# First patches ahead of the interpolation, normed rows transposed singly, a softplus part behind the image norm

### What is the reference?

```python
def tokens(x):
    outs = [level(x, idx, W, b, p) for idx, W, b, p in levels]       # patches 1, 2, 4 wide
    outs = [outs[0]] + [interp_linear(o, n_tokens) for o in outs[1:]]
    return concatenate(outs, axis=-1) @ Wf.T + bf

h = concatenate([tokens(x), txt], axis=1)                            # (4, 384, 192)

def attn(x):                                                          # on layernorm(h)
    x_branch, z = split(x @ in_proj_w.T, 2)
    u = silu(causal_conv4(x_branch) + conv_b)
    dt = softplus(u @ dt_w.T + dt_b)
    Bv, Cv = u @ B_w.T, u @ C_w.T
    ...                                                               # scan over 384 positions, 16 states
    y = (y + D_param * u) * silu(z)
    return layernorm(y @ out_w.T + x) * ln_g + ln_b

h = h + attn(layernorm(h))
h = h + experts(layernorm(h))                                         # top 2 of 8
```

### What does the change do?

In TensorE's list the first patch transposes go ahead of the interpolation, which is made in two halves, one before the fine level and one before the fused tokens, where fillers stood; two groups of fillers go and two become one filler shorter. The normed rows are transposed one by one, each as soon as it is ready, in all three chunks. ScalarE makes the text's last square ahead of the copy of the transposed patches. VectorE does three factors of the text's softplus where it did all, the fourth behind the norm of the first image chunk, and the last two operations behind the copy of the transposed rows' high part.

```diff
@@ -434,7 +434,7 @@
 
         RUNS = [(2 * P + K - 1, L), (0, P), (P, 2 * P + K - 1)]
         NORMS = [(0, 2), (0, 0), (0, 1), (1, 0), (2, 0), (1, 1), (2, 1), (1, 2), (2, 2)]
-        WARM = {"input weights": 10, "coarse levels": 2, "router rows": 2, "fine level": 2, "fused tokens": 2, "normed rows": 7, "convolution": 2,
+        WARM = {"input weights": 10, "coarse levels": 2, "router rows": 2, "normed rows": 6, "convolution": 1,
                 "first step": 10, "last rows": 11, "slots": 23, "first tile": 4}
         STEPS = NJ * S
 
@@ -666,7 +666,7 @@
             pool.wait_ge(ld_mix, 16 * N_MIX)
             def add_shift(n):
 
-                pool.wait_ge(xn_ready, n + 1)
+                pool.wait_ge(xn_ready, NB * (n + 1))
                 nc.gpsimd.tensor_tensor(h_tok[:, JS[n], :, :], h_tok[:, JS[n], :, :],
                                         ln_gb[:, 1:2, :].to_broadcast([P, NB, C]), ALU.add).then_inc(hb_rdy, 1)
 
@@ -674,7 +674,7 @@
 
                 if n == 0:
                     if s == 4:
-                        pool.wait_ge(xn_ready, 3)
+                        pool.wait_ge(xn_ready, 3 * NB)
                     elif s == 7:
                         pool.wait_ge(conv_step, 8 * 3)
                     elif s == 11:
@@ -839,7 +839,7 @@
                 nc.tensor.matmul(ps[0:EMB, patch_bank(jt)[1], :], w0T, t0[:, 512 * jt:512 * jt + 512],
                                  start=True, stop=True).then_inc(fine_ps, 1)
 
-            def interpolated(jt):
+            def interpolated(jt, halves=(0, 1)):
 
                 pe.wait_ge(coarse_sb, 7)
                 if jt == 0:
@@ -849,7 +849,7 @@
                 else:
                     pe.wait_ge(patch_sb, 2)
                     pe.wait_ge(fine_sb, 2)
-                for h in range(2):
+                for h in halves:
                     nc.tensor.matmul(ps[:, patch_bank(jt)[2] + h, 0:2 * C], i12[:, P * jt:P * jt + P],
                                      z12[:, 2 * C * h:2 * C * h + 2 * C], start=True, stop=False, skip_group_check=True)
 
@@ -861,21 +861,20 @@
                 mm.then_inc(fused_ps, 1)
 
             def norm_transposes(n):
-                pe.wait_ge(xn_ready, n + 1)
                 j, (a, b64) = JS[n], xt_bank(n)
                 if n == 1:
                     pe.wait_ge(coarse_sb, 7)
                 if n == 2:
                     pe.wait_ge(fused_sb, 2)
                 for b in range(NB):
-                    mm = nc.tensor.transpose(ps[:, a, P * b:P * b + P], xn[:, j, b, 0:P], ident)
-                mm.then_inc(xt_ps, 1)
-                for i in range(2):
-                    for pair in range(2):
-                        hb = CB * pair
-                        mm = nc.tensor.matmul(ps[hb:hb + CB, b64, P * i:P * i + P], xn[:, j, 2 * pair + i, P:C], ident,
-                                              start=True, stop=True)
-                mm.then_inc(xt_ps, 1)
+                    pe.wait_ge(xn_ready, NB * n + b + 1)
+                    low = nc.tensor.transpose(ps[:, a, P * b:P * b + P], xn[:, j, b, 0:P], ident)
+                    pair, i = divmod(b, 2)
+                    hb = CB * pair
+                    high = nc.tensor.matmul(ps[hb:hb + CB, b64, P * i:P * i + P], xn[:, j, b, P:C], ident,
+                                            start=True, stop=True)
+                low.then_inc(xt_ps, 1)
+                high.then_inc(xt_ps, 1)
 
             def project(xz, n, out_low, high_bank, at):
 
@@ -966,11 +965,10 @@
             coarse_rows()
             keep_warm(WARM["router rows"], 0)
             first_rows()
-            interpolated(0)
             patch_transposes(0)
-            keep_warm(WARM["fine level"], 7)
+            interpolated(0, (0,))
             fine_level(0)
-            keep_warm(WARM["fused tokens"], 7)
+            interpolated(0, (1,))
             fused_tokens(0)
             keep_warm(WARM["normed rows"], 0)
             norm_transposes(1)
@@ -1438,8 +1436,8 @@
             squares_of(0, 1, 3)
             patch_order(0)
             first_rows()
+            squares_of(0, 3, 4)
             patches_transposed(0)
-            squares_of(0, 3, 4)
             fine_level(0)
             load_table(ACT.Sqrt)
             fused_tokens(0)
@@ -1715,8 +1713,7 @@
                 j = JS[n]
                 inverse()
                 for b in range(NB):
-                    ins = normalise(0, xn[:, j, b, 0:C], h_tok[:, j, b, :], NB * j + b)
-                ins.then_inc(xn_ready, 1)
+                    normalise(0, xn[:, j, b, 0:C], h_tok[:, j, b, :], NB * j + b).then_inc(xn_ready, 1)
 
             def linear(n, g):
 
@@ -1755,21 +1752,31 @@
                 dve.wait_ge(split_step, 5 * n + 4)
                 v.tensor_copy(part, low).then_inc(split_step, 1)
 
-            def softplus(n):
+            def factors(n, start, stop):
 
                 lo, hi = RUNS[n]
-                e, poly, dtu = dt3[:, :, lo:hi], y3[:, :, lo:hi], dtu3[:, :, lo:hi]
-                for i, (_, b) in enumerate(LOG1P_PAIRS):
+                e, poly = dt3[:, :, lo:hi], y3[:, :, lo:hi]
+                for i in range(start, stop):
+                    b = LOG1P_PAIRS[i][1]
                     dve.wait_ge(square_rdy, 4 * n + i + 1)
                     if i:
                         dve.wait_ge(log_step, 4 * n + i)
                     v.scalar_tensor_tensor(poly, packed(squares[i], n, 6), b, e if i == 0 else poly,
                                            ALU.add, ALU.mult).then_inc(log_step, 1)
+
+            def time_steps(n):
+
+                lo, hi = RUNS[n]
+                e, poly, dtu = dt3[:, :, lo:hi], y3[:, :, lo:hi], dtu3[:, :, lo:hi]
                 dve.wait_ge(log_step, 4 * n + 4)
                 dve.wait_ge(linear_rdy, 2 * n + 2)
                 v.scalar_tensor_tensor(e, poly, LOG1P_SCALE, dtu, ALU.mult, ALU.add).then_inc(dt_rdy, 1)
                 dve.wait_ge(dt_rdy, n + 1)
                 v.tensor_tensor(dtu, e, u3[:, :, lo:hi], ALU.mult).then_inc(dtu_rdy, 1)
+
+            def softplus(n):
+                factors(n, 0, len(LOG1P_PAIRS))
+                time_steps(n)
 
             input_means(0)
             input_norm(0)
@@ -1781,14 +1788,16 @@
             linear(0, 0)
             linear(0, 1)
             split(0)
-            softplus(0)
+            factors(0, 0, 3)
             dve.wait_ge(a_exp, 1)
             v.tensor_scalar(a_neg[:, :, :], a_neg[:, :, :], -1.0, None, ALU.mult).then_inc(a_exp, 1)
             input_means(1)
             dve.wait_ge(fused_sb, 1)
             input_norm(1)
+            factors(0, 3, 4)
             dve.wait_ge(xt_ps, 4)
             v.tensor_copy(xt_b[:, :], ps[:, xt_bank(1)[1], 0:2 * P]).then_inc(xt_ready, 1)
+            time_steps(0)
             convolution(1)
             linear(1, 0)
             split(1)
```

### Where does the old version spend its time?

How to read it: one execution, slowest core, us unless ns; L and a number is a source line. 1 busy time by engine, 2 the same in 40 slices (tenths; PEclk the granted TensorE clock), 3 DMA queues, 4 the chain that set the end, 5 groups by cost and what they waited for, 6 DMA issues and landing times.

```text
span 425.8 us, 7188 instructions
## 1 busy us (share of the span) xinstructions
PE 374.5 (88%) x2279; PEld 281.9 (66%) x2279; DVE 291.1 (68%) x573; ACT 201.2 (47%) x517; POOL 233.6 (55%) x168
## 2 busy tenths in 40 slices
PE   3899999979997995779968799999999999999970
PEld 3475657645564562445634487699999999999960
DVE  4705548999899998997999697565456654466500
ACT  1256556675843556644547114053555434554340
POOL 5877740664527763756637203436566566665521
PEclk9979899999989996999979999599999999999995
DMA  7400004345345874686866551512323223233224
GB/s 205 87 9 12 9 5 118 98 116 133 107 150 139 242 247 142 167 273 207 265 198 186 144 228 38 159 21 39 56 37 46 47 37 49 43 43 44 35 28 120
DMA packets 37148, 46.11 MB, mean 108 GB/s; under 512 B 8513, under 2 KB 26114, under 8 KB 36546
## 3 DMA queue, kind: packets, MB, share of 16 engines
q1 hardware_dynamic: 29122, 38.74, 31.3%
q0 software_dynamic: 7328, 6.79, 11.2%
q10 hardware_dynamic: 672, 0.27, 0.2%
HBM read 39.89 MB, written 7.06 MB: 110 GB/s over the span
## 4 chain that ended last, share of the span: by engine, by line
PE 59%; DVE 18%; ACT 6%; POOL 5%; DMA 5%; issue 3%; SPq 2%; POOLq 0%; DVEq 0%; ACTq 0%
PE ps L1222 14%; PE ps L1198 11%; PE ps L1209 6%; DVE w_all L1821 5%; PE ps L1022 4%; DMA w_all<-bc_dram 3%; PE ps L1070 3%; POOL w_all L655 3%; POOL w_all L706 3%; DVE ps L1813 2%; PE ps L952 2%; PE ps L1024 2%; PE ps L1184 2%; DVE stats L1647 1%; DVE h_tok L1868 1%
## 5 line engine op out<-in xcount | busy, mean ns | idle before, releaser
L706 POOL TENSOR_TENSOR w_all<-w_all 128x768 f32<-128x768 f32 x47 | 78.8, 1680 | 79.2 <-DVE w_all L1821 33.5
L740 POOL DMA_INDIRECT sum_dram<-dtu_cm,tok_row x31 | 53.8, 1734 | 52.6 <-ACT dtu_cm L1603 22.4
L1022 PE MATMUL ps<-w_all,cst 128*128 128x512 f32 x96 | 55.6, 663 | 22.7 <-POOL w_all L706 22.2
L1821 DVE TENSOR_TENSOR_SCAN w_all<-decay,ps 128x780 f32<-128x780 f32 x40 | 71.1, 1779 | 2.1 <-POOL w_all L706 0.8
L2062 DVE COPY y_cm<-w_all 128x1158 f32 x15 | 13.1, 876 | 50.0 <-ACT z_cm L1589 49.2
L720 POOL DMA_INDIRECT dt_cm<-x_dram,tok_in x31 | 33.8, 1089 | 15.6 <-issue 8.5
L1603 ACT ACTIVATE dtu_cm<-ps,gate_q 128x192 f32<-128x192 f32 x31 | 13.0, 420 | 59.6 <-PE ps L1222 50.6
L1022 PEld LDWEIGHTS ps<-w_all,cst 128*128 128x128 f32 x96 | 16.6, 199 | 35.2 <-POOL w_all L706 30.3
L1813 DVE TENSOR_TENSOR ps<-dtu_cm,ps 128x768 f32<-128x768 f32 x40 | 37.9, 948 | 2.7 <-ACT ps L1502 2.5
L952 PE MATMUL ps<-cst 128*128 128x256 f32 x126 | 33.5, 423 | 6.5 <-DMA cst<-in_cst 6.5
L655 POOL DMA_INDIRECT w_all<-pix_rows,gidx x32 | 32.0, 1002 | 9.8 <-issue 9.8
(11 more groups left out here) (272 smaller groups left out, 737.4 us busy)
## 6 DMA issues: line engine op xcount, KB each, us to landing
w_all<-bc_dram SPq DMA_DIRECT2D x48, 256.0 KB, 3.6
w_all<-bc_dram SPq DMA_DIRECT2D x96, 64.0 KB, 3.7
w_all<-in_w_all SPq DMA_DIRECT2D x20, 289.0 KB, 4.4
w_all<-in_w_all SPq DMA_DIRECT2D x3, 1156.0 KB, 9.0
b_wide_sb<-bc_dram SPq DMA_DIRECT2D x8, 256.0 KB, 3.7
sum_dram<-h_tok SPq DMA_DIRECT2D x3, 384.0 KB, 5.0
out<-sum_dram SPq DMA_DIRECT2D x4, 288.0 KB, 3.6
b_wide_sb<-bc_dram SPq DMA_DIRECT2D x16, 64.0 KB, 3.9
```

The source lines that it names most:

```text
L706: nc.gpsimd.tensor_tensor(segments(hcs[at % 2]), inner(states[at % 2]), segments(c_sb[at % RING]), ALU.mult).then_inc(hc_rdy, 1)
L740: pool.indirect_dma_start(sum_dram, bass.IndirectOffsetOnAxis(ap=tok_row[:, i:i + 1].bitcast(U32), axis=0), y_out[:, i % NX, :], None, com ...
L1022: nc.tensor.matmul(sums[:, 0:4 * P], ident, hcs[at % 2][:, 0:4 * P], start=False, stop=at % S == S - 1, skip_group_check=True)
L1821: v.tensor_tensor_scan(states[p], fade, drive, 0.0, ALU.mult, ALU.add).then_inc(scanned, 1)
```

### How fast was the old version?

| | |
|---|---|
| median of three runs | 425.56 us (423.59 to 429.73) |
| profiled execution | 427.58 us, span 425.8 us |
| mean granted TensorE clock | 0.94 |
| TensorE matmuls busy | 374.5 us, 88% |
| VectorE busy | 291.1 us, 68% |
| ScalarE busy | 201.2 us, 47% |
| GpSimd busy | 233.6 us, 55% |
| chain that ended last | PE 59%, DVE 18%, ACT 6%, POOL 5%, DMA 5% |

### What was predicted before the run?

The prediction took a nearly gapless TensorE chain, with fillers holding the fine level, to bound the stretch before the scan; 1.8 + 0.3 + 0.4 = 2.5 us off 425.6 gave 423.1 us, 8 in 10 between 420.2 and 426.4.

### What happened to the run time?

New time over old: 1.0122, so slower.

The changed kernel takes 429.7 us, the median of four executions (427.04 to 430.57), beside 425.12 us for four of the kernel before. The ratio is 1.0122, with a 95% interval of 1.0071 to 1.0173: it is slower, by about 1.2%. The ratios here leave out executions far above the fastest of their kernel, while the medians hold all, so the two need not agree to the last tenth.

What follows compares the result with a forecast made beforehand.

Steps and rivals of the forecast that it cites:

- 1.8 us from the patch transposes going first: Before the fine level: half the interpolation covers ScalarE's patch copy, fillers go, fine level starts near 44.4 instead of 46.2 us.
- 0.3 us between fine level and fused tokens: On TensorE between these two stages: the interpolation's other half stands in place of fillers, saving 0.3 us more.
- 0.4 us from single transposes: After the last normed row: single transposes hide behind VectorE except about 0.3 us; of 0.9 us some 0.4 comes through.
- VectorE's moved softplus parts were free: Ahead of the convolution: the two operations after the last softplus factor fit in VectorE's 2.56 us wait and cost nothing.
- fourth factor: On VectorE between the norm and its copy for the projection: the last softplus factor, 0.94 us, cuts the transposes' gain.
- The scan passed the shift on: At the scan's start, when text and first image chunk are ready: the 2.5 us sum is passed on whole.
- the way to the other side: On TensorE: with fewer fillers the low clock may last into the projections, 5.7 us of matmuls and more, ending near 428 us.

### Why was the prediction wrong?

The forecast was 423.1 us, 2.5 us faster, as a sum of three savings on the way to the scan: 1.8 us from the patch transposes going first, 0.3 us between fine level and fused tokens, 0.4 us from single transposes of the normed rows. The kernel came out at 429.7 us, about 1.2% slower (ratio 1.0122, 1.0071 to 1.0173).

**The main cause.** TensorE ran at half its clock from about 42 to 55 us, through the whole path from the patches to the transposes of the normed rows. With the patch transposes first, TensorE has nothing to do behind the router rows until the gathered patches land: in the profiled execution it stood still for 2.62 us, and the matmuls that used to fill the places between the stages were gone. Then the fine level took 1.90 us instead of about 1.07, the fused tokens 2.56 instead of 1.32, and twelve filler matmuls 4.88 us. With ten unread matmuls put between the router rows and the patch transposes, and nothing else, the clock stayed at 1.00 in the profiled execution and the kernel took 422.5 us instead of 429.7 (medians; as ratios to the kernel before 1.0007, 0.995 to 1.0065, instead of 1.0122). That is the number that shows that the loss hangs on the low clock; which part of the change brings it on is not shown. The scan of the profiled execution began at 77.4 us; in an execution of the kernel before that took 421.44 us it began at 72.1, and 71.1 with the wait filled.

The Trainium skill, TensorE: Matmul & The Clock Gate, in its section on HAM oscillation, tells of a kernel whose waits for DMA drop the clock, so that each next burst of matmuls starts slow. The trace after is like it, with a wait of 2.62 us for gathered patches, shorter than the waits told of there, and a clock of 0.50 behind it. But in five of the seven traces with a fall TensorE had no wait ahead of it, among them the changed kernel with its fillers put back.

**The step that failed first: 1.8 us from the transposes going first.** The fine level did start when forecast, at 44.24 us against a forecast of 44.4, but by chance: TensorE came there 3 us earlier than in the trace that the forecast was read from, stood still for the patches, and then ran at the low clock. The saving was counted from 46.2 us, read from a profiled execution of 427.58 us, 2.0 above the median. There TensorE had run at a low clock from 26 to 33 us too, so it began the interpolation 3.1 us later (42.13 against 39.02 us) and found the patches ready. In a second execution of the kernel before, without that stretch, the router rows ended near 39.1 us, the patches landed at 40.7, and the fine level began at 43.95. There GpSimd's gathers set the start, and the interpolation ran in the time of that wait; moving it behind the patches takes work out of a free slot and puts it on the path, in place of fillers. Counted from the patches, at a clock of 1.00, it came to almost nothing: from the start of the patch transposes to the end of the fused tokens it was 4.54 us in the new order, with the wait filled, and 4.67 in the order and with the fillers of before (in a trace of that kernel with only the single transposes). That stands against the 1.8 and 0.3 us of the forecast. When the patches land differs between executions: ScalarE's reordering of them began between 38.5 and 41.5 us in nine traces, and the changed kernel's trace has one of the two latest.

**0.3 us between fine level and fused tokens.** The half of the interpolation took 1.58 us at the low clock, where 0.7 was forecast, and 0.84 with the wait filled.

**0.4 us from single transposes.** The step assumed that a transposed row costs TensorE the same whether done alone or in a batch. A chunk in a batch took 1.27 us (0.66 and 0.61). Alternating the two kinds it took 2.52 us at a clock of 1.00, 0.26 and 0.36 for each of the four rows. So from the end of the norm's last row to the projection it was 2.37 us with the wait filled, where the kernel before has 1.91; in the changed kernel it was 4.19, as the slow fillers still ran. There nothing of the transposes was hidden: one by one they took 2.35 us behind the fillers, in a kernel with the transposes in groups, and a low clock as long, 1.05 us. So some 1.3 us of the changed kernel's path is theirs, a part that the low clock brings out. By themselves, in the kernel before, the single transposes gave 424.5 us beside 424.1, a ratio of 1.0013 (0.9971 to 1.0054): the forecast gain is missing, and there the cost is within the measurement.

**What held.** VectorE's moved softplus parts were free: it still waited 0.74 us ahead of the convolution. The forecast had its fourth factor hold up the copy of the transposed rows that follows it; that was not borne out, as the copy waited 2.78 us for TensorE, and still 0.96 us with the wait filled. The scan passed the shift on, within the 2.1 us by which the time behind its start varies from trace to trace. And the way to the other side was named, the low clock lasting, at about 428 us; it was taken for a side case, and it was the main one. Its reason, the missing fillers, is not shown: with them put back the kernel still took 427.7 us.

**What stays open.** With the interpolation put back ahead of the patch transposes, and the fillers put back too, the kernel took 426.2 us (ratio 1.0074, 1.003 to 1.0119), with either of them alone 427.4 to 427.7; the intervals overlap, so their shares are not known. Nor is it known why 2 us stayed with both back, when the single transposes and the softplus parts came out 0.4 us above it each by themselves, within the measurement. What lowers the clock stays open: in five traces it fell without a wait of TensorE ahead, and in two with the same router rows it did not fall. The kernel before falls too, in both its traces; why the changed one loses more by it is shown only in part. What ends a slow stretch was not found either: with one and the same list of TensorE instructions it summed to 3.4 us in one trace and 13.6 in another.

### What carries over to other kernels?

Before a saving is read off a profile, compare that execution's time with the median and look at the granted clock ahead of the stretch: work that seems to hold the chain in a late execution may be filling a wait in an ordinary one. An engine's order around a transfer is chosen by when the data lands, over several executions; that independent work belongs ahead of the wait is likely but not shown here, as the interpolation put back there, alone, left the ratio at 1.0129. Matmuls that nobody reads can be worth more than they cost: ten of them, in front of the patch transposes, brought 7.2 us by the medians and some 5 by the ratios. Grouping instructions of one kind can beat starting each as early as possible.

### What did the runs show of the hardware?

- TensorE, busy without a gap, stayed at half its clock for twelve microseconds (42 to 54 us, 0.50 in every window of the kernel after), and rose while the fillers that began at 50.28 us ran. The Trainium skill, TensorE: Matmul & The Clock Gate, under What's actually happening, says that "the default state is throttled, and activity releases the throttle". In this trace the lower level stayed through twelve microseconds in which the profile shows TensorE busy, so for that stretch the two do not agree.
- The low level came behind the router rows, matmuls of 8 to 32 columns, with a wait behind them (2.62 us in the changed kernel) and without one (the changed kernel with its fillers put back, 0.66 from 39 to 42 us and 0.50 from 42). With the same router rows the clock stayed at 1.00 in two traces: the changed kernel with its wait filled, and the kernel before with the single transposes alone.
- A chunk's eight transposes of two kinds took 1.27 us in two groups and 2.52 us in alternation, at the same clock of 1.00.
- The kernel before spread from 419.61 to 430.36 us over 25 executions. Of the 6.1 us between two profiled ones (427.58 and 421.44), 2.6 had arisen when the scan began (74.7 and 72.1 us), and the slower one has the low clock from 26 to 33 us that the other lacks.
